# Routing to experts: rows scattered group by group into a DRAM region for each expert, last norm and output scatter moved into the experts' loop

**Profiler page.** One profiled execution on the slowest core, in us unless ns is written; L12 is line 12 of the kernel. 1 busy time (PEld: TensorE's weight loads), 2 busy tenths in 40 slices (PEclk: granted clock), 3 DMA queues, 4 the chain that ended last, 5 costly groups with the idle time before them and its releaser, 6 DMA issues. The chain is left out here.

```text
span 2593.4 us, 50341 instructions
## 1 busy us (share of the span) xinstructions
PE 2132.8 (82%) x15076; PEld 1430.3 (55%) x15077; DVE 1739.1 (67%) x4198; ACT 1281.3 (49%) x2668; POOL 987.1 (38%) x1491
## 2 busy tenths in 40 slices
PE   3999999999999999999846599999999999541890
PEld 2877877787788787778623233333333333230550
DVE  3666666666666666666567699999889998162234
ACT  1555555555555555555411056766666667510440
POOL 3766666666676666666523200000000000014006
PEclk9999999999999999999967589999999999855895
DMA  3000000000000000000011412121121100300112
GB/s 117 7 13 11 6 11 11 6 11 11 10 7 11 11 6 11 11 6 11 12 57 70 77 21 31 18 30 22 20 32 18 25 11 1 130 21 29 41 42 66
DMA packets 87884, 68.86 MB, mean 27 GB/s; under 512 B 48752, under 2 KB 75888, under 8 KB 87152
## 3 DMA queue, kind: packets, MB, share of 16 engines
q1 hardware_dynamic: 80128, 60.91, 10.5%
q0 software_dynamic: 2048, 4.20, 0.5%
q10 hardware_dynamic: 5616, 2.56, 0.3%
HBM read 48.07 MB, written 19.04 MB: 26 GB/s over the span
## 5 line engine op out<-in xcount | busy, mean ns | idle before, releaser
L1473 DVE TENSOR_REDUCE cmax<-ps_q 128x1 f32<-128x512 f32 x1024 | 640.5, 683 | 71.2 <-PE ps_q L1361 71.1
L1325 ACT ACTIVATE pT<-ps_t 128x1024 f32<-128x1024 f32 x512 | 495.9, 1023 | 291.2 <-PE ps_t L1378 291.1
L460 ACT ACTIVATE pr<-ps_s,nmax 128x320 f32<-128x320 f32 x512 | 265.5, 523 | 415.4 <-DVE nmax L748 414.1
L1361 PE MATMUL ps_q<-ka,qa 62*128 62x512 f32 x1024 | 396.8, 494 | 53.5 <-DMA ka<-parts_dram 26.7
L1361 PEld LDWEIGHTS ps_q<-ka,qa 62*128 62x128 f32 x1024 | 165.2, 191 | 390.4 <-DVE cmax L1473 329.0
L577 POOL TENSOR_SCALAR pr<-pr,prec 128x320 f32<-128x320 f32 x512 | 314.4, 625 | 0.0
L335 PE MATMUL ps_s<-KT,qT 128*128 (+1 forms) x2048 | 308.5, 277 | 0.0
L335 PEld LDWEIGHTS ps_s<-KT,qT 128*128 128x128 f32 x2048 | 283.6, 193 | 19.3 <-issue 12.8
L1298 POOL COPY vg<-v 128x36 f32<-128x36 f32 (+1 forms) x128 | 20.8, 219 | 695.4 <-PE ps_o L1389 695.2
L1389 PE MATMUL ps_o<-pT,vg 128*32 128x512 f32 x2048 | 275.0, 608 | 0.5 <-ACT pT L1325 0.3
L537 POOL TENSOR_TENSOR spare<-spare 128x1 f32<-128x1 f32 x321 | 104.9, 327 | 418.9 <-DVE prec L753 416.5
(11 more groups left out here) (232 smaller groups left out, 3295.3 us busy)
## 6 DMA issues: line engine op xcount, KB each, us to landing
gV<-gk_dram SPq DMA_DIRECT2D x66, 128.0 KB, 2.9
parts_dram<-part SPq DMA_DIRECT2D x16, 512.0 KB, 3.1
qa<-parts_dram SPq DMA_DIRECT2D x128, 64.0 KB
ka<-parts_dram SPq DMA_DIRECT2D x128, 64.0 KB
w<-in_w SPq DMA_DIRECT2D x2, 2048.0 KB, 10.8
xg<-xs_dram SPq DMA_DIRECT2D x40, 64.0 KB, 1.7
xs_dram<-zeros SPq DMA_DIRECT2D x39, 64.0 KB, 2.1
ys_dram<-yo ACTq DMA_DIRECT2D x39, 64.0 KB, 1.6
```

What stands on the lines that cost most here:

```text
L460: e = act.activation(pr[:, p % 2, a * KEYS:(a + 1) * KEYS], ps_s[p % 2][:, a, 0:KEYS], ACT.Exp, bias=nmax[:, p % 2, a:a + 1], scale=1.0, a ...
L1325: act.activation(pT[:, step % 2, 2 * k:2 * k + 2, :], ps_t[k][:, :, :], ACT.Exp, scale=SCALE1).then_inc(t_exp, 1)
L1361: pe.matmul(ps_q[bank(s, (kind, c))][:, :], qa[r, hg, a // 2, k * P:(k + 1) * P], ka[r, hg, a // 2, h * 512:(h + 1) * 512], start=True, st ...
L1473: dve.tensor_reduce(cmax[:, a, k, h:h + 1], ps_q[bank(s, (kind, c))][:, :], AX.X, ALU.max, negate=True).then_inc(unit_read, 1)
```

**Old kernel.**

| | us |
|---|---|
| median of 3 runs | 2598.02 (2595.02 to 2599.97) |
| profiled execution | 2595.2 |
| its span in the trace | 2593.4 |

**Reference program.**

```python
x = _layernorm(x + _L0_attn_ref(x, ...))
x = _layernorm(x + _L0_ffn_ref(x, L0_ffn_weight))
x = _layernorm(x + _L1_attn_ref(x, ...))          # ends with inter @ Wo + bo
x = _layernorm(x + _L1_ffn_ref(x, ...))

def _L1_ffn_ref(x, rms_w, gate_w, W1, b1, W2, b2):     # E = 8, F = 512, D = 128
    xn = x * rsqrt(mean(x * x) + 1e-6) * rms_w
    scores = softmax(xn @ gate_w.T)
    top1_idx, top1_score = argmax(scores), max(scores)
    for e in range(E):
        h = silu(xn @ W1[e] + b1[e])
        ye = h @ W2[e] + b2[e]
        out = where(top1_idx == e, ye, out)
    return out * top1_score
```

**Modification.** The sorted array becomes a table in DRAM with a region of 4096 rows for each expert, so that a row's place is known from its group's counts alone. A row is 258 numbers: the normalised input of the expert, the residual, the score and the token's number. SyncE zeroes the table (32768 rows, 33.8 MB) during the first attention, one 32nd of it after each tile's loads. `route` and `sort_tokens` become one block in which all groups are written out, two in flight, and GpSimd scatters each group's 8 tiles once its places are known. Afterwards a list `source` of row numbers for the 39 slots is made. In the experts' loop GpSimd gathers a slot's rows by that list, VectorE multiplies by the score, adds the residual and takes mean and variance, GpSimd takes the power, VectorE scales, and GpSimd scatters the finished rows to the output by token number; rows that pad a slot carry a number outside the output. `last_norm` is gone. The loops over groups and slots are written out instead of being loops on the engines.

```diff
@@ layer0_attention
+        def clear_rows(t):
+            sp.dma_start(rows_dram[bass.ds(t * FILL, FILL), :].rearrange("(k p) w -> p k w", p=P),
+                         blank[:, :].unsqueeze(1).to_broadcast([P, FILL // P, W])).then_inc(cleared, 16)
...
                 load_x((t + 2) % TILES, par)
                 store_segments(n, n % WIN)
                 load_segments(n, 1 - par)
-
+                clear_rows(t)
@@ route, sort_tokens -> route_and_scatter
+        def _(pool):
...
+            def scatter(g, tiles):
+                pool.wait_ge(placed, g + 1)
+                for k in tiles:
+                    t = g * RT + k
+                    pool.indirect_dma_start(rows_dram[:, :], bass.IndirectOffsetOnAxis(place[:, t:t + 1], 0),
+                                            wide[:, t, :], None).then_inc(scattered, 16)
+            roots(0)
+            roots(1)
+            roots(2)
+            scatter(0, range(0, RT // 2))
+            roots(3)
+            scatter(0, range(RT // 2, RT))
+            for g in range(1, RGROUPS):
+                scatter(g, range(RT))
+            pool.wait_ge(scattered, 16 * TILES)
...
+        def _(pe):
+            def front(g):
...
+                for b in range(2):
+                    pe.matmul(ps_p[:, b * 512:b * 512 + 512], ones[0:1, :],
+                              bo[0:1, :].unsqueeze(1).to_broadcast([1, 4, D]), start=True, stop=False,
+                              skip_group_check=True)
...
+            def ranks(g):
+                pe.wait_ge(chosen, g + 1)
+                pe.wait_ge(placed, g)
+                pe.matmul(ps_c[:, 0:RT * E], before[:, :], onehot[:, g, :, :].rearrange("p k e -> p (k e)"),
+                          start=True, stop=False, skip_group_check=True)
+                for k in range(RT - 1):
...
+            def places(g):
+                dve.wait_ge(ranked, g + 1)
+                do(dve.tensor_tensor(at[:, 0, :, :], ps_c[:, 0:RT * E].rearrange("p (k e) -> p k e", k=RT),
+                                     region[:, :].unsqueeze(1).to_broadcast([P, RT, E]), ALU.add))
+                do(dve.tensor_tensor(at[:, 1, :, :], at[:, 0, :, :], onehot[:, g, :, :], ALU.mult))
+                do(dve.tensor_reduce(placef[:, :], at[:, 1, :, :], AX.X, ALU.add))
+                dve.tensor_copy(place[:, g * RT:(g + 1) * RT], placef[:, :]).then_inc(placed, 1)
...
+            choose(3)
+            places(3)
+            slots()
@@ run_experts (XR, ZR = 8, 4)
+            def gather(j):
+                if j >= XR:
+                    pool.wait_ge(y_out[(j - XR) % ZR], 16 * ((j - XR) // ZR + 1))
+                pool.indirect_dma_start(xg[:, j % XR, :], None, rows_dram[:, :],
+                                        bass.IndirectOffsetOnAxis(source[:, j:j + 1], 0)).then_inc(x_in[j % XR], 16)
+            def deviation(j):
+                pool.wait_ge(var_done, j + 1)
+                pool.tensor_tensor(sv[:, j % ZR, 1:2], sv[:, j % ZR, 0:1], power[:, :], ALU.pow).then_inc(dev_done, 1)
+            def store(j):
+                pool.wait_ge(yo_done, j + 1)
+                pool.indirect_dma_start(out[:, :],
+                                        bass.IndirectOffsetOnAxis(xg[:, j % XR, TOKEN:TOKEN + 1].bitcast(I32), 0),
+                                        yo[:, j % ZR, :], None, bounds_check=TILES * P - 1, oob_is_err=False
+                                        ).then_inc(y_out[j % ZR], 16)
...
+            for j in range(SLOTS + 4):
+                if j + 3 < SLOTS:
+                    gather(j + 3)
+                if 0 <= j - 4:
+                    store(j - 4)
+                if 0 <= j - 2 < SLOTS:
+                    deviation(j - 2)
...
+            def merge(j):
+                e = dve.value_load(expert_of[0:1, j:j + 1], min_val=0, max_val=E - 1)
                 dve.wait_ge(y_ready, j + 1)
...
+                dve.wait_ge(yb_done, j + 1)
+                do(dve.scalar_tensor_tensor(z[:, j % ZR, :], yb[:, j % 2, :], xg[:, j % XR, SCORE:SCORE + 1],
+                                            xg[:, j % XR, D:2 * D], ALU.mult, ALU.add))
+                do(dve.bn_stats(st[:, j % ZR, :], z[:, j % ZR, :]))
+                do(dve.bn_aggr(mv[:, j % ZR, :], st[:, j % ZR, :]))
+                dve.tensor_scalar(sv[:, j % ZR, 0:1], mv[:, j % ZR, 1:2], EPS, None, ALU.add).then_inc(var_done, 1)
+            def scale(j):
+                dve.wait_ge(dev_done, j + 1)
+                if j >= ZR:
+                    dve.wait_ge(y_out[j % ZR], 16 * (j // ZR))
+                dve.tensor_scalar(yo[:, j % ZR, :], z[:, j % ZR, :], mv[:, j % ZR, 0:1], sv[:, j % ZR, 1:2],
+                                  ALU.subtract, ALU.mult).then_inc(yo_done, 1)
+            for j in range(SLOTS + 3):
+                if j < SLOTS:
+                    add_b1(j)
+                if 0 <= j - 3:
+                    scale(j - 3)
+                if 0 <= j - 2 < SLOTS:
+                    merge(j - 2)
-    for part in (route, sort_tokens, run_experts, last_norm):
+    for part in (route_and_scatter, run_experts):
```

More of the change, by code:

```diff
@@ L33 @@
 RING = 3
+E, F = 8, 512
+W = 2 * D + 2
+PAD = E * TILES * P
+FILL = PAD // TILES
 class Tally:
@@ L1601, in sem @@
             return ctx.enter_context(nc.semaphore(name))
-        xi = sb("xi", [P, RT, D])
         iT = sb("iT", [P, RC])
[L1605 to L1608, removed]
         xnT = sb("xnT", [P, RC])
-        st, mv, sv = sb("std", [P, RT, 6]), sb("mvd", [P, RT, 2]), sb("svd", [P, 4, RT])
+        xs = sb("xs", [P, 2, RT, D])
+        st = sb("std", [P, RT, 6])
+        mv = sb("mvd", [P, 2, RT, 2])
+        sv = sb("svd", [P, 2, 3, RT])
         lg = sb("lgd", [P, 4, RT, E])
         tops = sb("tops", [P, 5, RT])
-        ps_w = [ctx.enter_context(nc.psum_tensor(f"ps_w2{k}", [P, RC if k < 3 else 512], F32)) for k in range(4)]
-        xi_done = sem("xi_done")
+        onehot = sb("onehot", [P, RGROUPS, RT, E])
+        counted = sb("counted_d", [P, RGROUPS + 1, E])
+        group_sum = sb("group_sum", [P, E])
+        region = sb("region", [P, E])
+        at = sb("at", [P, 2, RT, E])
+        placef = sb("placef", [P, RT])
+        place = sb("place", [P, TILES], I32)
+        power, eps, rms_eps = sb("power_d", [P, RT]), sb("eps_d", [P, RT]), sb("rms_eps", [P, RT])
+        nowhere = sb("nowhere", [P, 1])
+        cnt = sb("cnt", [P, E])
+        total = sb("total", [P, E])
+        whole = sb("whole", [P, E], I32)
+        size = sb("size", [P, E])
+        ends = sb("ends", [P, 2, E])
+        first = sb("first", [P, E])
+        lim = sb("lim", [P, E])
+        shift_by = sb("shift_by", [P, E])
+        passed = sb("passed", [P, SLOTS, E])
+        member = sb("member", [P, SLOTS, E])
+        picked = sb("picked", [P, 2, SLOTS, E])
+        slotf = sb("slotf", [P, 5, SLOTS])
+        padid = sb("padid", [P, 1])
+        expertf = sb("expertf", [P, SLOTS])
+        ps_i = ctx.enter_context(nc.psum_tensor("ps_i", [P, RC], F32))
+        ps_p = ctx.enter_context(nc.psum_tensor("ps_p", [P, RC], F32))
+        ps_n = ctx.enter_context(nc.psum_tensor("ps_n", [P, RC], F32))
+        ps_l = ctx.enter_context(nc.psum_tensor("ps_l", [P, 512], F32))
+        ps_c = ctx.enter_context(nc.psum_tensor("ps_c", [P, 512], F32))
         i_turned = sem("i_turned")
@@ L1617, in route @@
         proj_done = sem("proj_done")
+        added = sem("added_d")
+        var_done = sem("var_done_d")
+        r_done = sem("r_done")
+        q_done = sem("q_done")
+        x3_done = sem("x3_done")
         xn_done = sem("xn_done")
@@ L1624, in route @@
         filled = sem("filled_d")
+        pad_filled = sem("pad_filled")
+        pad_stored = sem("pad_stored")
         chosen = sem("chosen")
[L1626 to L1629, removed]
+        ranked = sem("ranked")
+        placed = sem("placed")
+        scattered = sem("scattered")
+        pool_step = sem("pool_step_d")
         own_step = sem("own_step_d")
-        FRONT_STEPS, BACK_STEPS = 7, 6
         block = ctx.enter_context(nc.Block())
@@ L1639, in _ @@
                 sp.dma_start(dst, src).then_inc(weights, 16)
[L1640 to L1642 removed]
+            sp.wait_ge(pad_filled, 2)
+            sp.dma_start(rows_dram[PAD:PAD + P, :], pad[:, :]).then_inc(pad_stored, 16)
             sp.wait_ge(weights, ALL_WEIGHTS)
[L1644 removed]
+            sp.wait_ge(pad_stored, 16)
         @block.gpsimd
         def _(pool):
[L1648 removed]
+            own = Tally(pool, pool_step)
             pool.memset(ones[:, :], 1.0).then_inc(filled, 1)
@@ L1664, in _, with roots @@
-            group(0)
-            with pool.Fori(1, RGROUPS) as n:
-                group(n)
+            pool.memset(counted[:, 0, :], 0.0).then_inc(filled, 1)
+            pool.memset(nowhere[:, :], NOWHERE).then_inc(filled, 1)
+            pool.memset(pad[:, 0:TOKEN], 0.0).then_inc(pad_filled, 1)
+            pool.wait_ge(filled, 6)
+            def roots(g):
+                s = g % 2
```

(284 more changed lines are left out.)

290 lines of the change are left out of this document (70 added, 220 removed).

**Outcome.** Run time went down by 2.4%.

The changed kernel takes 2534.4 us, median of 4 runs (2533.71 to 2535.1), against 2598.86 us (2595.02 to 2599.97) before: a ratio of 0.9755, 95% interval 0.9738 to 0.9771. That is 64 us faster, against 102 forecast; the range of 2476 to 2522 was missed. The profiled execution took 2534.41 us, its span in the trace is 2532.6 us (2593.4 before).

The account below looks back on a forecast made before the run. GpSimd, with its waits, was to bound the experts' loop at 3.2 us a tile, just above TensorE's 3.1. Terms -53 - 55 + 4 + 2 = -102 took 2598 to 2496 us, range 2476 to 2522.

Parts of the forecast that it names:

- its waits will probably make it the bound at 3.2 us: Experts' loop: GpSimd's 3.05 us a tile, with waits, passes TensorE's 3.1 and sets 3.2; 4 us back over 39 tiles.
- 80 us from the first addition of the routing to the last places: Routing: about 80 us to the last group's places, part of reaching the first tile near 2354 instead of 2407.
- the scatter group by group, about 30 us: Before the experts: 24 of 32 scatters, 1.27 us each, hide under the routing of later groups, about 30 us.
- the last norm inside the loop, 55 us less at the end: Kernel's end: the last norm of 64 us shrinks to one tile's norm and one scattered store, about 9 us.
- the zeroing is free: First attention: zeroing 34 MB runs on a queue that is mostly idle, and was given 2 us.
- The strongest case for a slower kernel: First attention: each 1 MB zeroing, some 8 us, delays segment loads; 32 x 8 = 256, at 2752 us; slower 0.03.
- Rows that come too late: Experts' loop, follow-up rival: gathers three slots ahead arrive late; 12 buffers change nothing, five ahead gains at least 20 us.

**Why the prediction was wrong in size, and where it was right.**

The main cause of the missed gain is one buffer ring. The change made the kernel 64 us faster, 2598.86 to 2534.4 us, where 102 were forecast. In the experts' loop GpSimd gathers the rows of a slot three ahead into a ring of 8 buffers, and stores the finished rows of a slot four back. The buffer it gathers into is that of five slots back, whose store it issued one step earlier. That store takes 2.3 us to land, and GpSimd stood still for it in 30 of 39 tiles, 32.5 us in all. With 12 buffers and no other edit the kernel took 2506.96 us, 27 less than the changed kernel's 2534.35 run again, and the wait was gone.

- **The step that failed: "its waits will probably make it the bound at 3.2 us".** It was forecast that GpSimd would set the pace of the loop at 3.2 us a tile, 4 us more for the loop than before. The loop was priced by GpSimd's instructions: two transfers of 1.27 us and a power of about 0.5. GpSimd did become the bound, and those prices were right: 1.0 us and 0.3 idle for each transfer, 0.59 for the power, and with 12 buffers a tile takes 3.23 us. But the loop took 154.0 us, 3.95 a tile, because the instruction of a transfer ends when it is issued and its data land later. A tile ran gather 1.0 us, gap 0.3, then 2.5 from the start of the store to the next gather, 2.3 of it the landing: 3.84 us from gather to gather. The prediction priced issues and never followed which landing each wait stands for. This step cost 29 of the 41 us by which the sum missed in the trace (102 us forecast, 60.8 measured).
- **A term that was too small: 80 us from the first addition of the routing to the last places.** It took 93 us (2254.5, where the kernel before had its first addition, to 2347.4). Bias and rank matmuls were named as work that comes to TensorE at half clock, but not priced as time in which VectorE stands still. The bias costs 5.7 us of it: with its addition back on VectorE the stretch from the start of the routing to the first tile took 119.4 us instead of 125.0, and the kernel 2528.72 us, 5.6 less. The ranks take 4.3 us a group between the chosen expert and the place, and VectorE waited 12.8 us for them; issuing the seven counting matmuls of each group twice made the same stretch 11.3 us longer (136.1 against 124.8), of 12.4 us added. So more of them costs nearly in full; what taking them away would give back was not tried. Nor was the wait for the logits, which grew from 3.0 us to 13.2. How the other 7 us divide stays open.
- **Right: the scatter group by group, about 30 us.** 24 of the 32 scatters were to hide under the routing of later groups. With all of them put after the last places the kernel took 2565.28 us, 31 more.
- **Right: the last norm inside the loop, 55 us less at the end.** From the loop's last addition to the end it was 65.4 us and is 12.7, so 52.7 less. This is read from the two traces alone; no run put the old stage back.
- **Right: the zeroing is free.** The strongest case for a slower kernel was that each zeroing of 1 MB would hold up the loads of the first attention, 32 times some 8 us. Each took 5.7 us to land, the queue has some 40 us for each tile, and the routing began at 2240.9 us, 2242.4 before. What did land later is the load of the input tile that is issued behind it, 4.8 us instead of 2.1; it is asked for two tiles ahead, and up to 1300 us TensorE was busy 1161.1 us, 1160.9 before. This too is read from the traces; no run left the zeroing out.
- **Rows that come too late were no cause.** Asking for them five slots ahead instead of three, with 12 buffers, took 2507.81 us against 2506.96.

The Trainium skill prices a DMA that GpSimd issues, under "DMA: Bandwidth & Descriptors", section Anatomy of one DMA — SWDGE (gpsimd) path, at about 2.0 us fixed plus its bytes at 436 GB/s; for the 64 KB of a store that is 2.15 us as an estimate by that page. The trace agrees, with 2.3 us as the median.

**What to carry to other kernels.**

When one engine issues both the transfer that frees a buffer and the one that fills it again, count in steps how far apart the two stand, and set the landing time, not the issue time, against that distance; the ring needs a slot for every slot ahead, every slot of lag behind, and the landing. Here 8 buffers with three slots ahead left one step for a landing of 2.3 us and cost 27 us; 12 buffers with five ahead left three steps, and no gather waited for a store. In a stage cut into groups, work handed to another engine between two steps of the same group is a wait even when that engine has time to spare (TensorE was busy 70.8 of 101 us), so price it in the chain and not only in the busy time.

**What the runs showed of the hardware.**

- An indirect transfer costs GpSimd the same with twice the row: scatters of 512 bytes a row took 0.97 us and 0.30 idle, those of 1032 bytes 0.99 and 0.3.
- Zeroing 33.8 MB beside a busy TensorE left it alone: from 0 to 1300 us TensorE was busy 1160.9 us before and 1161.1 with it. A load of 64 KB issued right behind such a transfer of 1032 KB on the same queue landed after 4.8 us instead of 2.1.
- A power of a single column on GpSimd took 0.59 us, not an eighth of the 1.64 us for eight columns: there is a fixed part.
